# A loading form, a matmul order and some fillers in a four-layer token mixer

## The chip, the cores and the metric

The program runs on all 8 cores of one Trainium2 chip. Each core does the same work on 2 of the 16 images and exchanges nothing with the others. The metric is the device time of the slowest core in microseconds. A kernel's time is the median of several runs.

The engines have short names here. PE is TensorE (PEld its weight loads), DVE is VectorE, ACT is ScalarE, POOL is GpSimd and SP is SyncE, whose queue issues nearly all DMAs. PSUM is the memory that PE writes to, in eight banks; SBUF is the memory that all engines work from.

## The reference, cut to what matters

```python
h = tokens(x)                                  # 64x64 images cut into 16 patches, layer norm, projection to 192
h = concatenate([h, txt], axis=1)              # 16 + 128 = 144 tokens of width 192 per image
h = h + attention_1(layernorm(h))              # 12 heads, causal mask
h = h + attention_2(layernorm(h))              # 12 heads; a gated low-rank part (8 experts, top 2) is added to q, k, v
h = h + attention_3(layernorm(h))              # two softmaxes per head, the second taken off with a learned weight
h = h + experts(layernorm(h))                  # 8 routed experts (top 2) and a shared one, width 384, silu
```

Every attention has its own projection from 192 to 3 x 192 (queries, keys, values), with a bias in the first two and none in the third. The first two mix the tokens of an image. The third, as its reshapes stand in the kernel, mixes the heads within a token, and its stage is called mixing here.

## The kernel before, in words

A core holds 2 x 144 = 288 tokens. The width of 192 is kept as two chunks of 96 rows (R = 96, C = 2), with a 97th row of ones where a bias has to be added. The instruction order of each engine is written out by hand, one block per engine, and the engines wait for one another through counting semaphores. An engine's instructions run in the order in which they stand; an instruction that waits holds all behind it.

**DMA.** The SP block issues the loads at the start, layer after layer: constants and token weights, the first projection `w_qkv[0]`, and then for each layer the list `layer[l]`. Ahead of the lists of the second and third layer it issues the raw weights of experts 0 and 1 (`raw_in`). Weights that have a bias row are tensors of 97 rows. For the first two layers line 352 loads 96 of these rows and the bias row comes by a small load of its own. The third layer's `w_qkv[2]` is loaded by line 355 as it is declared, with 97 rows; its last row is not read by any instruction. After the lists, the raw weights of experts 2 to 8 are loaded into two buffers in turn, each after the expert that used the buffer has been split.

**POOL.** It splits the weights of the first five experts into a rounded part and a rest: `rounded(e)` (copies, lines 407 to 410), then `rests(e)` (subtractions, lines 385 to 388 and 396). It starts after the first layer's keys are there, waits for the raw weights of each expert, and with expert 2 it waits, ahead of its last subtractions, for `adrep`, a copy of the low-rank products. ACT rounds expert 3.

**Layer norm between the layers.** PE sums the squares (line 1142), issues 7 fillers, and waits for DVE's inverse square root (lines 648 to 655, eight small operations, each waiting for the one before). PE then spreads the result over the rows (line 1125) and DVE scales (line 755).

**Fillers.** `keep_clock(n, bk)` (line 1034) issues n matmuls of 128x512 over a constant into PSUM bank bk. Nobody reads the result.

**Second layer's attention.** After the projections and their low-rank part (line 1169), PE waits for the copies of the queries and keys (`q1_ready`, `q_ready`, `kbd_ready`), then runs the first scores of image 0, the values of image 0, further scores, the values of image 1, and so on. `values_in` has two parts: one for the 128 first keys (reads `y` and the low-rank product `ad`), and one for the last 16 tokens (reads `yrep` and `adrep`). Each has four matmuls over the width (line 1181) and two over the low rank (line 1184). DVE in its order takes the maxima of image 0 (line 801), copies the values (lines 791 and 794), spreads the queries (line 718) and takes the maxima of image 1; ACT takes the exponentials. Later DVE normalises the tail's weights (line 826) and forms its tail products (line 830).

**End of mixing.** PE sums the products of heads and values (`sum_values`, line 1370) per third of the tokens and half of the width. ACT copies each sum out, and `mix_project` (line 1379) projects it into banks 6 and 7. For the last third DVE first halves the number of products (line 317, semaphore `halves_done`). Then follow `mean_of_product(3)` (line 1133), the sums of squares for the fourth layer norm (line 1420), the router's products (line 1429) and the experts (lines 1446 to 1465).

Of the kernel before, what the change touches and what calls it, by code (L numbers as in the profile page):

```python
# [30 lines left out]
C, R = 2, 96  # L31
# [54 lines left out]
def program(nc, a, out):  # L86
    ctx = ExitStack()
    with ctx:
# [9 lines left out]
        def full(t):  # L98
            return t[tuple(slice(None) for _ in t.shape)]
# [230 lines left out]
        @block.sync  # L330
        def _(sp):
            sp.dma_start(tok_x, a["tok_x"]).then_inc(ld_x, 16)
            sp.dma_start(tok_gb, a["tok_gb"]).then_inc(ld_x, 16)
            sp.dma_start(btok, a["btok"]).then_inc(ld_text, 16)
            for i in range(NW):
                sp.dma_start(wtok[:, i * KW:(i + 1) * KW], a["wtok"][:, i * KW:(i + 1) * KW]).then_inc(ld_w[i], 16)
                if i == 2:
                    sp.dma_start(full(const), a["const"]).then_inc(ld_const, 16)
            sp.dma_start(w_qkv[0][0:R], a["w_qkv0"][0:R]).then_inc(ld_qkv, 16)
            sp.dma_start(w_qkv[0][R:R + 1, 0], a["w_qkv0"][R:R + 1, 0]).then_inc(ld_qkv, 16)  # L340
            sp.dma_start(masks, a["masks"]).then_inc(ld_masks, 16)
            def raw_in(e):

                sp.dma_start(raw_a[:, e % 2], a["wgu_a"][:, e]).then_inc(ld_raw[e % 2], 16)
                sp.dma_start(raw_b[:, e % 2], a["wgu_b"][:, e]).then_inc(ld_raw[e % 2], 16)
                sp.dma_start(raw_d[:, e % 2], a["wdn"][:, e]).then_inc(ld_raw[e % 2], 16)

            for l in range(3):
                if l:
                    raw_in(l - 1)  # L350
                for t, n in layer[l]:
                    if t.shape[0] == R + 1 and l < 2:
                        sp.dma_start(t[0:R], a[n][0:R]).then_inc(ld_l[l], 16)
                    else:
                        sp.dma_start(full(t), a[n]).then_inc(ld_l[l], 16)
                for t, n in biases[l]:
                    sp.dma_start(t[R:R + 1, 0], a[n][R:R + 1, 0]).then_inc(ld_l[l], 16)
            for e in range(2, E1):
                sp.wait_ge(w_split, e - 1)
                raw_in(e)  # L360
            sp.wait_ge(b_ready, 1)
            sp.dma_start(out[DA:D], o_ab[0:DB, 1]).then_inc(stored, 16)
            sp.wait_ge(stored, 32)
# [664 lines left out]
        def _(pe):  # L1028
# [143 lines left out]
            def values_in(l, b, which=slice(0, 2)):  # L1172

                for m, lhs, lhs_ad, col in (
                        (128, lambda i, r: y[0:r, i, b * T:b * T + 128], ad[:, b * T:b * T + 128], 0),
                        (R, lambda i, r: yrep[0:r, i, b].rearrange("p n h -> p (n h)"),
                         adrep[:, b].rearrange("p n h -> p (n h)"), D))[which]:
                    dst = ps[0:m, VALUE_BANKS[b], col:col + D]
                    for i in range(C):
                        r = rows(i)  # L1180
                        ins = mm(dst, lhs(i, r), w_qkv[l][0:r, i, 2 * D:3 * D], start=i == 0,  # L1181
                                 stop=i == C - 1 and l == 0)
                    if l == 1:
                        ins = mm(dst, lhs_ad, lora_b[:, 2 * D:3 * D], start=False, stop=True)
                if which.stop == 2:
                    ins.then_inc(v_done, 1)
# [78 lines left out]
            for l in range(2):  # L1265
                if l == 1:
                    layernorm(l)
                    pe.wait_ge(ld_l[l], loads[l])
                    for c in range(C):
                        pe.wait_ge(y_ready, 2 * l + c + 1)  # L1270
                        for i in range(NT):
                            r = rows(c)
                            ins = mm(ps[0:TR, GATE_LOGITS + i, 0:NE], y[0:r, c, i * TR:(i + 1) * TR],
                                     w_gate[0:r, c, :], start=c == 0, stop=c == C - 1)
                    ins.then_inc(logits_done, 1)
                    for c in range(C):
                        ins = mm(ps[:, LORA, 0:N], lora_a[:, c, :], y[0:R, c, :], start=c == 0, stop=c == C - 1)
                    ins.then_inc(down_lora, 1)
                    project(l, 1, 0)
                    project(l, 1, 1).then_inc(k_done, 1)  # L1280
                    project(l, 0, 0)
                    pe.wait_ge(disp_ready, 1)
                    for i in range(NT):
                        ins = tr(ps[:, DISPATCH, i * TR:(i + 1) * TR],
                                 disp_x[:, i, :, :].rearrange("p e r -> p (e r)"), ident[0:TR, 0:TR])
                    ins.then_inc(disp_done, 1)
                    project(l, 0, 1).then_inc(q_done, 1)
                    pe.wait_ge(ad_ready, 1)
                    project_lora(1).then_inc(k_done, 1)
                    project_lora(0).then_inc(q_done, 1)  # L1290
                    pe.wait_ge(adrep_ready, 1)
                pe.wait_ge(yrep_ready, l + 1)
                if l == 1:
                    pe.wait_ge(q1_ready, 1)
                pe.wait_ge(q_ready, l + 1)
                pe.wait_ge(kbd_ready, l + 1)
                scores_a(l, 0, 0)
                if l == 0:
                    pe.wait_ge(ld_l[0], loads[0])
                    for n in range(2):  # L1300
                        for c in range(C):
                            ins = mm(ps[R:R + 1, 7, n * D + c * R:n * D + (c + 1) * R], b_out[:, n, c:c + 1],
                                     ident[0:R, 0:R], start=True, stop=True)
                    ins.then_inc(bias_done, 1)
                values_in(l, 0)
                pe.wait_ge(k_ready, 2 * l + 1)
                scores_a(l, 0, 1)
                values_in(l, 1)
                pe.wait_ge(v_ready, G * l + 1)
                if l == 1:  # L1310
                    pe.wait_ge(kbd_ready, 3)
                scores_a(l, 1, 0)
                pe.wait_ge(v_ready, G * l + 2)
                pe.wait_ge(bias_copied, 2)
                scores_a(l, 1, 1)
                transposes_a(l, 0, 0)
                scores_a(l, 0, 2)
                scores_b(l, 0)
                transposes_a(l, 0, 1)
                transposes_a(l, 1, 0)  # L1320
                scores_a(l, 1, 2)
                scores_b(l, 1)
                transposes_a(l, 1, 1)
                transposes_a(l, 0, 2)
                keep_clock(3, bank(0, VALUES))
                transposes_b(l, 0)
                transposes_a(l, 1, 2)
                values(l, 0, 0)
                transposes_x(l, 0)
                if l == 0:  # L1330
                    keep_clock(3, bank(1, VALUES))
                transposes_b(l, 1)
                if l == 0:
                    keep_clock(1, bank(1, VALUES))
                transposes_x(l, 1)
                values(l, 0, 1).then_inc(pv_done[0], 1)
                for c in range(C):
                    ins = values(l, 1, c)
                ins.then_inc(pv_done[1], 1)
                pe.wait_ge(w_centred, C * (l + 1))  # L1340
                for b in range(G):
                    pe.wait_ge(o_ready[b], l + 1)
                    for c in range(C):
                        for i in range(C):
                            ins = mm(ps[0:R, bank(b, c), 0:T], w_c[0:rows(i), i, c * R:(c + 1) * R],  # L1345
                                     o[0:rows(i), i, image(b)], start=i == 0, stop=i == C - 1)
                    ins.then_inc(proj_done, 1)
# [57 lines left out]
            sum_values(1, 1)  # L1405
            mix_project(1, 0)
            mix_project(1, 1)
            pe.wait_ge(halves_done, 2)
            sum_values(2, 0, H // 2)
            mix_project(2, 0)  # L1410
            pe.wait_ge(halves_done, 3)
            sum_values(2, 1, H // 2)
            mix_project(2, 1)


            mean_of_product(3)
            for c, r in ((0, DA), (1, DB + 1)):
                pe.wait_ge(sq_done, 2 * 3 + c + 1)
# [172 lines left out]
```

## Time and profile before

| what | us |
|---|---|
| median of 3 runs | 200.75 |
| lowest and highest run | 199.84, 213.93 |
| profiled execution, its own time | 201.5 |
| its span on the slowest core (core 4) | 199.7 |
| span of the other cores | 195.0 to 198.1 |
| PE busy in the span | 185.7 (93%) |
| DVE busy | 138.6 (69%) |
| ACT busy | 79.8 (40%) |
| POOL busy | 47.9 (24%) |

The span runs from the first to the last instruction of a core; the rest of an execution's time lies around it. A busy share is an average over stages that have different limits. Matmuls are pipelined, and a matmul's shown end includes its way through the array, so that the next one starts before it; the distance between starts is what one costs in a row.

### The profile page before, as it was taken

Reading aid. Unit: us, or ns where it says so; the run is one execution under the profiler, and the core shown is the slowest. Engines: PE = TensorE matmul, PEld = TensorE weight load, DVE = VectorE, ACT = ScalarE, POOL = GpSimd, SP = SyncE. Lnnn points to the kernel's source line nnn. Section 1 sums busy time; section 2 is a strip of 40 time slices with the busy share of each in tenths; the row PEclk is TensorE's granted clock in tenths of the full one; section 3 lists DMA queues with packets and bytes.
Section 4 is the critical chain, followed back from the end, with each engine's and each line's share of the span. In section 5 each row is a group of like instructions: output and inputs, shape, how many; then the busy total and the mean of one; then the engine's idle time right before and its main releaser. Section 6 shows DMA issues by size and latency. Waiting matters only on the chain.

```text
span 199.7 us, 3747 instructions; the slowest of 8 cores (195.0 to 199.7 us)
## 1 busy us (share of the span) xinstructions
PE 185.7 (93%) x1387; PEld 149.6 (75%) x1387; DVE 138.6 (69%) x351; ACT 79.8 (40%) x264; POOL 47.9 (24%) x100
## 2 busy tenths in 40 slices
PE   7894999999979999899999999999999999999992
PEld 2461476686956565667859899867999999999991
DVE  0685357779357557784579999836759987998572
ACT  2040134697114143973531011024437654673430
POOL 6000007998192498920000000000030000000001
PEclk9999699999999999999999999999699999999999
DMA  5999992271600064251000000000000344000001
GB/s 142 259 303 265 292 268 87 67 209 43 233 7 0 0 213 143 81 170 52 2 0 3 0 0 3 0 0 3 0 0 0 92 155 191 3 0 0 3 2 44
DMA packets 7578, 16.66 MB, mean 83 GB/s; under 512 B 1509, under 2 KB 2725, under 8 KB 7560
## 3 DMA queue, kind: packets, MB, share of 16 engines
q1 hardware_dynamic: 7000, 16.08, 26.6%
q10 hardware_dynamic: 560, 0.34, 0.7%
q8 instruction: 11, 0.18, 0.4%
q14 instruction: 7, 0.06, 0.1%
HBM read 16.19 MB, written 0.22 MB: 82 GB/s over the span
## 4 chain that ended last, share of the span: by engine, by line
PE 68%; DVE 16%; DMA 7%; SPq 2%; ACT 2%; issue 2%; POOLq 0%; DVEq 0%
DMA work<-in_wtok 7%; PE ps L1446 4%; PE ps L1449 4%; PE ps L1450 4%; PE ps L1448 4%; PE ps L1447 4%; PE ps L1370 3%; PE ps L1355 3%; PE ps L1197 3%; PE ps L1181 3%; PE ps L1260 2%; PE ps L1088 2%; PE ps L1345 2%; DVE work L325 2%; PE ps L1362 2%; PE ps L1163 2%
## 5 line engine op out<-in xcount | busy, mean ns | idle before, releaser
L1034 PE MATMUL ps<-filler 128*128 128x512 bf16 x73 | 22.8, 429 | 2.4 <-POOL ones_d L371 1.3
L595 ACT ACTIVATE work<-ps 128x288 f32<-128x288 f32 x27 | 11.1, 412 | 25.6 <-PE ps L1450 25.5
L495 ACT ACTIVATE work<-ps,nmax 128x128 f32<-128x128 f32 (+1 forms) x48 | 18.4, 529 | 6.8 <-DVE nmax L801 6.8
L977 DVE TENSOR_TENSOR work<-work,ps 128x288 f32<-128x288 f32 x24 | 10.8, 452 | 8.9 <-ACT work L595 7.4
L1446 PE MATMUL ps<-y_hi,wa_hi 128*128 128x288 f32 x54 | 16.9, 312 | 0.0
L1449 PE MATMUL ps<-y_hi,wb 128*128 128x288 f32 x54 | 16.3, 303 | 0.0
L1448 PE MATMUL ps<-y_hi,wa_lo 128*128 128x288 f32 x54 | 16.3, 302 | 0.0
L1447 PE MATMUL ps<-y_lo,wa_hi 128*128 128x288 f32 x54 | 16.3, 302 | 0.0
L1450 PE MATMUL ps<-y_lo,wb 128*128 128x288 f32 x54 | 16.3, 302 | 0.0
L424 POOL TENSOR_TENSOR work<-work,mean 128x288 f32<-128x288 f32 (+1 forms) x2 | 1.6, 834 | 61.0 <-DVE work L979 61.0
L1034 PEld LDWEIGHTS ps<-filler 128*128 128x128 bf16 x73 | 7.5, 111 | 10.5 <-issue 5.6
L979 DVE TENSOR_TENSOR work<-work,ps 128x288 f32<-128x288 f32 x27 | 12.2, 453 | 1.8 <-PE ps L1450 0.7
L396 POOL TENSOR_TENSOR wb<-raw_b,wb 64x192 fp32r<-64x192 f32 x20 | 11.2, 592 | 7.1 <-DVE adrep L866 6.8
L983 DVE TENSOR_TENSOR hid_lo<-work,hid_hi 128x288 fp32r<-128x288 f32 x27 | 12.2, 450 | 0.1
L427 POOL TENSOR_TENSOR work<-work 64x288 f32<-64x288 f32 x1 | 0.8, 785 | 47.7 <-DVE work L1022 47.7
L407 POOL CAST wa_hi<-raw_a 128x384 fp32r<-128x384 f32 x8 | 4.2, 522 | 32.5 <-DVE work L724 27.0
L495 ACT ACTIVATION_READ_ACCUMULATOR work<-ps,nmax 128x1 f32 x48 | 11.8, 247 | 0.0
L601 ACT CAST hid_hi<-work 128x288 fp32r<-128x288 f32 x27 | 11.5, 426 | 0.7 <-DVE work L979 0.7
L1370 PE MATMUL ps<-const,work 96*96 96x96 f32 x120 | 11.2, 249 | 0.3 <-DVE work L325 0.3
L385 POOL TENSOR_TENSOR wa_lo<-raw_a,wa_hi 128x192 fp32r<-128x192 f32 x20 | 11.2, 593 | 0.5 <-POOL wb L396 0.2
L1370 PEld LDWEIGHTS ps<-const,work 96*96 96x96 f32 x120 | 10.7, 165 | 0.6 <-DVE work L325 0.5
L1448 PEld LDWEIGHTS ps<-y_hi,wa_lo 128*128 128x128 f32 x54 | 10.6, 196 | 0.0
(281 smaller groups left out, 481.4 us busy)
## 6 DMA issues: line engine op xcount, KB each, us to landing
raw_a<-in_wgu_a SPq DMA_DIRECT2D x9, 384.0 KB, 3.7
raw_b<-in_wgu_b SPq DMA_DIRECT2D x9, 384.0 KB, 4.2
work<-in_wtok SPq DMA_DIRECT2D x5, 576.0 KB, 10.2
raw_d<-in_wdn SPq DMA_DIRECT2D x9, 288.0 KB, 6.0
w_qkv<-in_w_qkv SPq DMA_DIRECT2D x2, 432.0 KB
work<-in_tok_x SPq DMA_DIRECT2D x1, 480.0 KB, 3.5
w_qkv<-in_w_qkv SPq DMA_DIRECT2D x1, 436.5 KB
w_out<-in_w_out SPq DMA_DIRECT2D x2, 144.0 KB, 14.2
```

Source lines behind the costliest of these rows:

```text
L385: tt(wa_lo[:, s, n, f], raw_a[:, r, n, f], wa_hi[:, s, n, f].bitcast(F32), ALU.subtract)
L495: ins = fn(pa[:, b, hh // HC, 0:KEYS[l], hh % HC], src, ACT.Exp, bias=nmax[:, b, hh:hh + 1], accum_out=total[:, b, hh:hh + 1])
L601: copy(hid_hi[:, j % 4], u_hid[:, j % 4]).then_inc(hidhi_ready, 1)
L979: tt(u_hid[:, i], (t_hid if e else s_hid)[:, i], ps[:, up_bank, 0:N], ALU.mult).then_inc(up_used, 1)
L983: tt(hid_lo[:, j % 4], u_hid[:, j % 4], hid_hi[:, j % 4].bitcast(F32), ALU.subtract)\
L1034: mm(ps[:, bk, :], full(filler), filler[:, :].unsqueeze(1).to_broadcast([128, 4, 128]), start=True, stop=True)
L1370: ins = mm(ps[0:R, 2 * i + c, 0:TR], prod[i][:, b * D + c * R:b * D + (c + 1) * R], ident[0:TR, 0:TR], start=b == 0, stop=b == terms - 1)
L1446: mm(dst, wa_hi[:, s, n, cols], y_hi[:, 0], start=True, stop=False)
L1447: mm(dst, wa_hi[:, s, n, cols], y_lo[:, 0], start=False, stop=False)
L1448: mm(dst, wa_lo[:, s, n, cols], y_hi[:, 0], start=False, stop=False)
L1449: mm(dst, wb[:, s, n, cols], y_hi[:, 1], start=False, stop=False)
L1450: mm(dst, wb[:, s, n, cols], y_lo[:, 1], start=False, stop=True).then_inc(done, 1)
```

## The change

Three edits. The load of the third projection's weights takes the form with 96 rows, as for the other layers, and the 97th row, unused, is no longer loaded. In the second layer PE computes the first part of image 0's values (the 128 first keys) ahead of the waits for queries and keys, and the second part at the old place. At the end of mixing six fillers are put between the sums and the projections, and ahead of the mean of the product.

```diff
                 for t, n in layer[l]:
-                    if t.shape[0] == R + 1 and l < 2:
+                    if t.shape[0] == R + 1:
                         sp.dma_start(t[0:R], a[n][0:R]).then_inc(ld_l[l], 16)
                     else:
                         sp.dma_start(full(t), a[n]).then_inc(ld_l[l], 16)
...
                 pe.wait_ge(yrep_ready, l + 1)
                 if l == 1:
+                    values_in(l, 0, slice(0, 1))
                     pe.wait_ge(q1_ready, 1)
                 pe.wait_ge(q_ready, l + 1)
                 pe.wait_ge(kbd_ready, l + 1)
...
-                values_in(l, 0)
+                values_in(l, 0, slice(l, 2))
                 pe.wait_ge(k_ready, 2 * l + 1)
...
             mix_project(1, 1)
+            keep_clock(1, 1)
             pe.wait_ge(halves_done, 2)
             sum_values(2, 0, H // 2)
+            keep_clock(1, 1)
             mix_project(2, 0)
+            keep_clock(2, 1)
             pe.wait_ge(halves_done, 3)
             sum_values(2, 1, H // 2)
+            keep_clock(1, 1)
             mix_project(2, 1)
+            keep_clock(1, 1)
             mean_of_product(3)
```

## Rows read from the trace of the kernel before

**Rows 1.** List of cores: span and mean granted clock of each.
```profile
core 0: 195.1 us, clock 0.999
...
core 4: 199.7 us, clock 0.983
```

**Rows 2.** Timeline, DMA queue of SP: start, duration, issue.
```profile
20.94 0.30 SPq L355 DMA_DIRECT2D w_qkv<-in_w_qkv  x1
```

**Rows 3.** Windows: length, engines' busy time, granted clock, DMA share, GB/s.
```profile
20.94:30.00 9.06, 8.99 (x53) 5.45 (x49) 4.38 (x24) 2.55 (x8) 0.00 (x0) 0.87 1.01 278
...
46.00:50.00 4.00, 3.90 (x48) 2.90 (x48) 3.72 (x12) 2.62 (x9) 3.35 (x7) 1.00 0.06 26
```

**Rows 4.** Timeline, POOL, expert 2: start, duration, [idle before, releaser].
```profile
54.28 0.50 POOL L407 CAST wa_hi<-raw_a 128x384 fp32r<-128x384 f32 x1 [4.85 <-DMA raw_d<-in_wdn]
...
56.96 2.23 POOL L385 TENSOR_TENSOR wa_lo<-raw_a,wa_hi 128x192 fp32r<-128x192 f32 x4
...
60.38 0.59 POOL L388 TENSOR_TENSOR db<-raw_d,db 128x192 fp32r<-128x192 f32 x1
```

**Rows 5.** Timeline, DVE: inverse square root, first and last operation, second and third layer.
```profile
57.39 0.16 DVE L648 TENSOR_SCALAR rs<-ps 96x3 int32<-96x3 int32 x1 [1.46 <-PE ps L1142]
...
59.84 0.19 DVE L655 SCALAR_TENSOR_TENSOR rs<-rt,rs 96x3 f32<-96x3 f32 x1
...
97.95 0.16 DVE L648 TENSOR_SCALAR rs<-ps 96x3 int32<-96x3 int32 x1 [1.46 <-PE ps L1142]
...
99.28 0.16 DVE L655 SCALAR_TENSOR_TENSOR rs<-rt,rs 96x3 f32<-96x3 f32 x1
```

**Rows 6.** Timeline, PE, second layer norm.
```profile
57.22 1.67 PE L1034 MATMUL ps<-filler 128*128 128x512 bf16 x7
60.08 0.45 PE L1125 MATMUL ps<-const,rs 96*96 96x96 f32 x3 [1.19 <-DVE rs L655]
```

**Rows 7.** Timeline, PE and DVE, second layer's first scores and values.
```profile
67.37 2.10 PE L1169 MATMUL ps<-ad,lora_b 128*96 128x288 f32 x8
...
70.18 0.38 PE L1034 MATMUL ps<-filler 128*128 128x512 bf16 x1 [0.70 <-DVE q L877]
...
71.17 0.92 PE L1181 MATMUL ps<-w_qkv,y 97*128 97x192 f32 x4
...
72.26 0.81 PE L1181 MATMUL ps<-w_qkv,yrep 97*96 97x192 f32 x4
...
76.49 0.42 DVE L791 COPY va<-ps 128x96 f32<-128x96 f32 x2 [1.39 <-PE ps L1184]
```

**Rows 8.** Timelines, DVE's tail products in both layers, POOL's last subtractions.
```profile
48.55 0.99 DVE L830 TENSOR_TENSOR work<-pb,const 96x96 f32<-96x96 f32 x2
...
83.86 2.26 POOL L396 TENSOR_TENSOR wb<-raw_b,wb 64x192 fp32r<-64x192 f32 x4
...
86.36 0.42 DVE L830 TENSOR_TENSOR work<-pb,const 96x96 f32<-96x96 f32 x2
```

**Rows 9.** Timeline, PE and DVE, end of mixing.
```profile
127.19 1.23 PE L1370 MATMUL ps<-const,work 96*96 96x96 f32 x12
128.41 0.76 DVE L317 TENSOR_TENSOR work<-work 96x576 f32<-96x576 f32 x1
...
128.75 0.69 PE L1379 MATMUL ps<-o,w_c 96*128 96x96 f32 x4 [0.33 <-ACT o L572]
...
129.27 1.21 PE L1370 MATMUL ps<-const,work 96*96 96x96 f32 x12
```

**Rows 10.** Windows, core 4: the clock is the number ahead of the DMA share.
```profile
120.00:139.00 19.00, 17.74 (x155) 15.15 (x154) 13.52 (x31) 3.69 (x12) 0.00 (x0) 1.00 0.00 1
...
139.40:142.80 3.40, 3.40 (x17) 3.40 (x16) 2.36 (x9) 1.87 (x4) 0.00 (x0) 0.50 0.00 0
```

**Rows 11.** Timelines, DVE: the fourth layer norm's start on core 4, then on core 0.
```profile
133.47 0.16 DVE L648 TENSOR_SCALAR rs<-ps 96x3 int32<-96x3 int32 x1 [1.12 <-PE ps L1420]
...
129.83 0.16 DVE L648 TENSOR_SCALAR rs<-ps 96x3 int32<-96x3 int32 x1 [1.12 <-PE ps L1420]
```

## The prediction, made before the changed kernel was run

> **What bounds the kernel now.** I read four views in this order. The list of cores says which core sets the time: core 4, span 199.7 us, while core 0 needs 195.1 [rows 1]. The profiled execution took 201.5 us, so 1.8 us lie around the span; it is 0.75 us above the median of 200.75, and I make the sum on 201.5 and move it to the median at the end. The chain of waits on the page then shows that PE is busy or just behind DVE nearly all the way, so only what stands on PE's in-order queue, or on a DVE operation that PE waits for, can move the end. Then the issue times of the DMA queue and the DMA share by window show the third projection's weights: issued at 20.94, and from 46 to 50 us the core's 16 engines are at a share of 0.06 with 26 GB/s [rows 2, 3]. A share of 0.06 is one engine of sixteen. Last, the timelines of POOL, DVE and PE show who pays.
>
> **Step 1: weights as 96 rows.** The number of DMAs stays the same, and so does the work of the SP queue: one issue of 0.30 us [rows 2], off the path. The 97-row load sits on one engine, and the weights of expert 2, issued behind it, have their share of that engine queued behind it. POOL therefore idles 4.85 us, until 54.28, before it rounds expert 2 [rows 4]. Its two-input subtractions start at 56.96 and end at 60.97 (60.38 + 0.59) [rows 4], right over DVE's inverse square root of the second layer, which takes from 57.39 to 60.03, that is 2.64 us; the same eight operations in the third layer, with POOL idle, take from 97.95 to 99.44, 1.49 us [rows 5]. PE waits for them: seven fillers start at 57.22 and end at 58.89, then 1.19 us idle, then the spread at 60.08 [rows 6].
>
> With 96 rows over all engines the expert weights are there when POOL asks. POOL's whole block moves 4.85 us earlier: the subtractions run from 52.11 to 56.12, before 57.39. The chain then takes 1.49 and ends at 58.88, and the spread starts near 58.97, 0.09 us behind the fillers: a gain of 60.08 - 58.97 = 1.11 us. Bounds: above 1.19, the whole wait; below a loss of 0.57, if POOL's earlier block now slows DVE work on the path between 49.4 and 56.1 as it slows a pair of tail products (0.99 for 0.42, [rows 8]). That end is far: what DVE does there are outputs and residuals read from PSUM, with PE busy beside them. I take 1.11: from 20.94 to 30 us, where the 96-row weights of the second layer are among the loads in flight, the share is 1.01 at 278 GB/s [rows 3], so a load of that form is nearer to "spread" than to "one engine". What is late next is the filler block itself, at 58.89.
>
> The Trainium skill, page DMA: Bandwidth & Descriptors, section "Why a DMA increments its semaphore by 16 and not by 1", says that a load runs on the largest count of engines up to 16 that divides its row count on both sides, so 97 rows give one engine and 96 give sixteen. The share of 0.06 agrees for 97; by that rule the load does leave the one engine, and the term is 1.11 with no case left in which POOL still waits for it.
>
> **Step 2: half of image 0's values first.** PE ends the low-rank products of the projections at 69.47 (67.37 + 2.10) and idles 0.70 us until 70.18, waiting for DVE's copy of the queries [rows 7]. The moved half is six matmuls, four from 71.17 and two behind them; the other half starts at 72.26, so it costs 72.26 - 71.17 = 1.09 us. It needs neither the queries nor the keys, so it can start at once. If it overlaps the end of the products as the two halves overlap now, it ends at 70.40 and the first scores come 0.22 us later than today; if it starts only at 69.47 and ends with its own drain (1.25 us), they come 0.54 later. Everything on PE behind the second half comes 1.09 minus that earlier: 0.87 or 0.55, and I take 0.7. Who gains is DVE: it idles 1.39 us at 76.49 for the values of image 1 [rows 7], and behind that wait in its queue stand the spread queries, the maxima of image 1, and through them the exponentials. The wait this adds is a delayed first maximum of 0.2 to 0.5 us, with DVE idle around it.
>
> Part of it is lost later. POOL's last subtractions run from 83.86 to 86.12, anchored to the low-rank copy, not to the scores. DVE's two tail products start at 86.36, just behind, and take 0.42 us together; under POOL, in the first layer, the pair took 0.99 [rows 8]. Moved 0.7 us earlier, the first of them falls under POOL and costs about half of 0.99 - 0.42, 0.25 us. Step 2 gives 0.7 - 0.25 = 0.45. Bounds: 0.87 above; below, a loss of 0.54 if the delayed scores turn out to set the end.
>
> **Step 3: six fillers.** Seven of them take 1.67 us [rows 6]; with a last one of 0.38, as a single one takes [rows 7], the distance from one to the next is (1.67 - 0.38)/6 = 0.21 us. Place by place: one before the sums that start at 127.19 on PE's own pace: 0.21. One before the product at 128.75, where PE idles 0.33 for ACT's copy [rows 9]: hidden, 0. Two before the sums at 129.27: DVE's last halving ends at 129.17 (128.41 + 0.76), so PE is there at the same moment as its data and both fillers are on the path: 0.43. One in front of the second such wait: 0. One ahead of the mean of the product, PE's own pace: 0.21. Together four of six, 0.85 us. Without ACT's copies the two hidden ones would cost 0.43 more. Bounds: 0.43, if DVE's halvings had slack for half of it, and six whole fillers, 6 x 0.38 = 2.3.
>
> What they could give back is the clock. On core 4 it was granted at 0.50 from 139.40 to 142.80, the lower level of 1.2 GHz [rows 10], at the start of the experts. From the fourth layer norm to the end core 4 takes 199.7 - 133.47 = 66.2 us, core 0, without a drop, 195.1 - 129.83 = 65.3 [rows 1, 11]: the drop costs 0.9 us. But right ahead of it PE ran the router's products of eight columns each, and the place of the new fillers, around 129.27, lies ten microseconds before the drop, in a stretch with the clock at 1.00 throughout [rows 9, 10]. I count nothing for it. The Trainium skill, page TensorE: Matmul & The Clock Gate, section "Terms", puts the penalty at the throttled time times one minus the ratio: 3.4 x 0.5 = 1.7 us. The 0.9 of the rows decides, since the first experts wait for the router's weights as well.
>
> **Sum.** -1.11 - 0.45 + 0.85 = -0.7 us on core 4: 201.5 becomes 200.8, and at the median 200.75 becomes 200.0.
>
> **Rivals.** *The fillers hold the clock up* (0.22): then 0.9 more goes on the slowest core, and the median is 199.1. For it: the drop is on the core that sets the time; against: core 0 does the same work without a drop of that cost, so it seems to hang on when the stretch falls, and the fillers leave the stretch right ahead of the drop as it is. *The load does not free POOL in time, or the slowest core is one whose chain POOL missed* (0.16): step 1 gives 0, and -0.45 + 0.85 = +0.4, 201.15. For it: the overlap of POOL and DVE is an accident of some microseconds [rows 4, 5]. *Slower, the fillers at full price* (0.10): each of the six, at the end of mixing, holds the next matmul back for its whole 0.38 us, since each stands in front of a wait or a change of operands; 2.3 - 1.56 = +0.75, 201.5. It decides from 0.26 us a filler on; against it is the distance of 0.21 among seven in a row.
>
> **Chances and range.** The forecast has 0.52. Runs of the kernel before lie from 0.9 below the median (199.84) to 0.75 above it (the profiled 201.5). The forecast then spans 199.1 to 200.9, the clock rival reaches down to 198.2, the other two up to 202. Leaving out a tenth at each end gives 198.5 to 201.7. Two per cent, about what a measurement of this kernel can tell from no change, is 4.0 us: below 196.7 needs three times the sum of gains (0.05), above 204.8 more than all fillers at full price with no gain (0.03), and 0.92 lies between.
>
> **What would show it.** Step 1: no share of 0.06 between 46 and 50 us, POOL's rounding of expert 2 without a wait, and the second layer's square root in about 1.5 us with PE's spread directly behind its fillers. Step 2: no idle time in front of the first scores' filler, DVE's wait for image 1's values ending 0.7 us earlier relative to the low-rank products, and the tail products longer. Step 3: the stretch from the last halving to the fourth layer norm longer by 0.85, with clocks as they were. I am wrong if the clock at the experts' start stays full on all cores, if the fillers stretch mixing by over 1.5 us, or if PE's wait of 1.19 is still there.

## The result, and the profile after

The changed kernel takes 199.15 us (median of 10 runs, lowest 198.03), the kernel before 200.82 us in the same session (median of 10, lowest 199.84). The ratio is 0.9913 with a 95% interval of [0.9885, 0.9942], a gain of 1.75 us (200.82 x 0.0087) between 1.2 and 2.3. The forecast was 200.0, a gain of 0.7. The time lies in the range, but the gain is more than twice the one worked out, so a step of the sum is wrong in size. In some executions of either kernel one core or a whole die has a lower mean clock and the time is several per cent longer; the ratios leave these out. The profiled execution took 198.4 us on a span of 196.6.

List of cores, changed kernel (span, mean granted clock):

```profile
core 0: 196.6 us, clock 0.991
...
core 4: 195.7 us, clock 1.000
```

The slowest core is another one than in [rows 1], and the cores now lie closer together, from 194.2 to 196.6 us. So I cut every core's span at the same instructions and compare stage by stage. "Core 4 before" and "core 0 after" are the slowest cores of the two profiles; behind them stand the values of all eight cores.

| stage, from one named instruction to another (us) | core 4 before | core 0 after | all cores before | all cores after |
|---|---|---|---|---|
| start to the end of the token projection | 22.21 | 21.05 | 19.5 to 22.2 | 19.4 to 21.1 |
| to the second layer norm's L648 | 35.19 | 35.47 | 34.60, two 35.1 to 35.2 | 34.73, one 35.47 |
| L648 to the end of `adrep` (L866) | 10.20 | 9.06 | 9.40 to 10.20 | 9.06 on all |
| to the first maximum (L801) | 3.69 | 3.81 | 3.69 | 3.81 |
| to image 1's first maximum | 7.65 | 6.30 | 7.2 to 7.8 | 6.3, two 5.65 |
| to the third layer norm's L648 | 19.01 | 19.40 | 18.8 to 19.4 | 19.2 to 19.4 |
| to the last halving of mixing (L317) | 31.22 | 31.23 | 31.22 | 31.23 |
| to the fourth layer norm's L648 | 4.30 | 5.06 | 4.30 | 5.06 |
| to the end | 66.25 | 65.23 | 65.25 or 66.3 | 65.25 or 66.3 |

The spans of the two slowest cores differ by 3.1 us. Of this, -1.16 is the time at which their loads came and -1.02 a drop of the clock at the experts' start that one of the two cores happened to have and the other not; both appear in either kernel on some cores. So does a drop at the start: the values of 35 us in the second row belong to cores whose clock was granted at 0.50 from 20 to 22 us, core 4 before and core 0 after among them; it makes +0.15 of the difference. What belongs to the change are the rows in the middle: -1.14, +0.12, -1.35, +0.39 and +0.76, and +0.13 in the second row on the cores that had 34.60. Together that is -1.1 us.

**Step 1.** The issues on SP's queue, then a window of DMA (length, busy times, granted clock, DMA share, GB/s), then POOL, DVE and PE around the second layer norm; all of core 0 of the changed kernel.

```profile
21.11 0.52 SPq L353 DMA_DIRECT2D w_qkv<-in_w_qkv  x1
21.67 1.28 SPq L355 DMA_DIRECT2D w_mix<-in_w_mix  x1
```

```profile
46.00:50.00 4.00, 3.93 (x54) 2.67 (x57) 3.35 (x10) 2.74 (x10) 3.75 (x9) 1.00 0.07 7
```

```profile
48.58 0.50 POOL L407 CAST wa_hi<-raw_a 128x384 fp32r<-128x384 f32 x1 [0.17 <-POOL wb L396]
...
51.30 2.24 POOL L385 TENSOR_TENSOR wa_lo<-raw_a,wa_hi 128x192 fp32r<-128x192 f32 x4
...
54.74 0.60 POOL L388 TENSOR_TENSOR db<-raw_d,db 128x192 fp32r<-128x192 f32 x1
```

```profile
48.70 0.50 DVE L819 COPY work<-inv 128x192 f32<-128x192 f32 x1
...
56.52 0.16 DVE L648 TENSOR_SCALAR rs<-ps 96x3 int32<-96x3 int32 x1 [1.46 <-PE ps L1142]
...
57.85 0.16 DVE L655 SCALAR_TENSOR_TENSOR rs<-rt,rs 96x3 f32<-96x3 f32 x1
```

```profile
56.34 1.67 PE L1034 MATMUL ps<-filler 128*128 128x512 bf16 x7
58.07 0.45 PE L1125 MATMUL ps<-const,rs 96*96 96x96 f32 x3
```

POOL no longer waits 4.85 us for expert 2 [rows 4] but 0.17, and its subtractions end at 55.34, over a microsecond ahead of L648. The square root takes 1.49 us (56.52 to 58.01) instead of 2.64 [rows 5], and PE's spread follows its fillers without a wait [rows 6]. What is new is L819: POOL's roundings now start while DVE copies, the copy takes 0.50 us where it takes 0.26 on core 0 of the kernel before. That fits the 0.13 us of the second row of the table, though no run isolates it.

**Step 2.** PE, then DVE, core 0 of the changed kernel.

```profile
65.36 2.10 PE L1169 MATMUL ps<-ad,lora_b 128*96 128x288 f32 x8
67.30 0.82 PE L1181 MATMUL ps<-w_qkv,y 97*128 97x192 f32 x4
...
68.28 0.38 PE L1034 MATMUL ps<-filler 128*128 128x512 bf16 x1
```

```profile
73.59 0.42 DVE L791 COPY va<-ps 128x96 f32<-128x96 f32 x2 [1.39 <-PE ps L1184]
...
74.25 1.51 DVE L718 TENSOR_TENSOR qbd<-q,const 96x96 f32<-96x96 f32 x4
```

```profile
82.94 1.00 DVE L830 TENSOR_TENSOR work<-pb,const 96x96 f32<-96x96 f32 x2
```

The moved half starts at 67.30, inside the end of the low-rank products, and PE has no idle time ahead of the first scores' filler. That filler starts 2.92 us after L1169 started (68.28 - 65.36), against 2.81 in [rows 7]: 0.11 later. The tail products take 1.00 instead of the 0.42 of [rows 8], because POOL's last subtractions are still running.

**Step 3.** PE, end of mixing, core 0 of the changed kernel.

```profile
124.34 0.38 PE L1034 MATMUL ps<-filler 128*128 128x512 bf16 x1
124.56 1.18 PE L1371 MATMUL ps<-const,work 96*96 96x96 f32 x12
125.58 0.38 PE L1034 MATMUL ps<-filler 128*128 128x512 bf16 x1
126.06 0.69 PE L1380 MATMUL ps<-o,w_c 96*128 96x96 f32 x4
126.59 0.60 PE L1034 MATMUL ps<-filler 128*128 128x512 bf16 x2
127.02 1.18 PE L1371 MATMUL ps<-const,work 96*96 96x96 f32 x12
...
129.05 0.38 PE L1034 MATMUL ps<-filler 128*128 128x512 bf16 x1
```

Each filler on PE's own pace moves the next matmul by about 0.22 us (124.34 to 124.56, twice that from 126.59 to 127.02). The one at 125.58 lies in the wait for ACT's copy. The stretch is longer by 0.76 us on all eight cores, and the experts' start still loses the clock on four of them (66.3 us in the last row of the table). Windows around it, core 5 of the changed kernel:

```profile
134.00:136.00 2.00, 2.00 (x10) 2.00 (x10) 1.41 (x7) 1.43 (x2) 0.00 (x0) 0.54 0.03 8
136.00:140.00 4.00, 4.00 (x27) 4.00 (x26) 2.44 (x10) 1.96 (x6) 0.00 (x0) 0.80 0.00 0
```

**The question.** The stages explain a gain of about 1.1 us; the comparison says 1.75, and at least 1.2. Part of the gain may come in executions that the two profiles don't show.

### The profile page after: what moved, and what is told of

The parts are those of the page before. It is cut to its first block, busy times and chain, and to the rows that moved or that the text cites. A ratio compares the mean times of both kernels' runs of the same rounds, so it can differ in the third digit from the quotient of the medians.

```text
span 196.6 us, 3759 instructions; the slowest of 8 cores (194.2 to 196.6 us)
## 1 busy us (share of the span) xinstructions
PE 185.5 (94%) x1393; PEld 148.7 (76%) x1393; DVE 137.7 (70%) x351; ACT 79.8 (41%) x264; POOL 47.9 (24%) x100
## 4 chain that ended last, share of the span: by engine, by line
PE 68%; DVE 16%; DMA 6%; ACT 3%; SPq 3%; issue 2%; POOLq 0%; DVEq 0%
DMA work<-in_wtok 6%; PE ps L1452 4%; PE ps L1456 3%; PE ps L1455 3%; PE ps L1454 3%; PE ps L1453 3%; PE ps L1371 3%; PE ps L1356 3%; PE ps L1197 3%; PE ps L1181 3%; PE ps L1260 2%; PE ps L1088 2%; PE ps L1034 2%; PE ps L1346 2%; DVE work L325 2%; PE ps L1363 2%
## 5 line engine op out<-in xcount | busy, mean ns | idle before, releaser
L1034 PE MATMUL ps<-filler 128*128 128x512 bf16 x79 | 24.5, 420 | 1.7 <-POOL ones_d L371 1.3
L1034 PEld LDWEIGHTS ps<-filler 128*128 128x128 bf16 x79 | 8.1, 110 | 9.1 <-issue 3.9
L1452 PEld LDWEIGHTS ps<-y_hi,wa_hi 128*128 128x128 f32 x54 | 10.1, 188 | 0.5 <-DVE work L979 0.5
```

The costliest lines, as they stand in the source:

```text
L1034: mm(ps[:, bk, :], full(filler), filler[:, :].unsqueeze(1).to_broadcast([128, 4, 128]), start=True, stop=True)
L1452: mm(dst, wa_hi[:, s, n, cols], y_hi[:, 0], start=True, stop=False)
```

## The experiments

Theory A: the wait of PE ahead of L1125 costs more than its own length. In some executions of the kernel before, the granted clock falls behind it, and 96 rows take the wait and the drop away together. Rival B: step 1 is worth its 1.1 us, and the rest is step 2 or scatter. Rival C: the fillers give back clock. An edit shifts the numbers of the lines behind it: L720 in one kernel can be L718 of the kernel before.

| kernel | ratio to before | 95% interval |
|---|---|---|
| the change | 0.9913 | 0.9885 to 0.9942 |
| e1_rows: 96 rows alone | 0.9930 | 0.9891 to 0.9969 |
| e2_values: early values alone | 0.9951 | 0.9903 to 0.9998 |
| e3_fillers: six fillers alone | 1.0058 | 1.0023 to 1.0092 |
| e4_no_fillers: the change without fillers | 0.9892 | 0.9803 to 0.9981 |
| e11_no_fillers_2: the same, measured again | 0.9884 | 0.9816 to 0.9952 |
| e8_more_cover: before, with five more fillers over the square root | 0.9955 | 0.9909 to 1.0002 |
| e5_pool_held: the change, POOL put back over the square root | 0.9980 | 0.9945 to 1.0015 |
| e6_router_fillers: fillers among the router's products instead | 0.9863 | 0.9813 to 0.9913 |
| e7_split_later: no fillers, fifth expert split later | 0.9796 | 0.9746 to 0.9846 |
| e9_rests_later: its subtractions later still | 0.9808 | 0.9754 to 0.9862 |
| e10_rests_router: e9 and e6 together | 0.9829 | 0.9765 to 0.9893 |

### Each part alone

**96 rows alone**

```diff
-                    if t.shape[0] == R + 1 and l < 2:
+                    if t.shape[0] == R + 1:
```

> The kernel before with the 96-row load alone. Theory (POOL's split of expert 2 moves out of DVE's way): from the second layer norm's start to the low-rank copy all eight cores take 9.06 us, as after the change, where the kernel before took 9.40 to 10.20; the square root takes 1.49 us on all; up to the second layer norm 0.13 us more on each core. The late cores gain most (10.20 - 9.06 - 0.13 = 1.0 us), so the time falls by 0.5 to 1.0 us, ratio 0.995 to 0.9975. Rival (the gain of the change was the second step's and the start's scatter): ratio within 0.999 to 1.001.

The gain is 1.4 us (201.08 x 0.007; 0.6 to 2.2). L648 to `adrep` takes 9.06 us on all eight cores, the later stages are as before, and 3 of 8 cores lose the clock at the experts' start. In the stages that is 0.2 to 1.0 us, by the core (9.40 to 10.20 less 9.06, less 0.13); the ratio again says more, though its interval begins at 0.6.

**Early values alone**

```diff
                 if l == 1:
+                    values_in(l, 0, slice(0, 1))
                     pe.wait_ge(q1_ready, 1)
...
-                values_in(l, 0)
+                values_in(l, 0, slice(l, 2))
```

> The kernel before with the early half of image 0's values alone. Theory (as read from the trace after): from the low-rank copy to the first maximum 0.12 us more, from there to image 1's first maximum 0.9 to 1.3 us less, from there to the third layer norm up to 0.4 us more, in all 0.4 to 0.8 us less on each core; ratio 0.996 to 0.998. Rival (it only gains together with the earlier split of expert 2, since DVE's spread of the queries ran faster by luck of POOL's phase): 0.2 us or less, ratio over 0.999.

The gain is 1.0 us (0.0 to 2.0), barely clear of none. The second layer's stages are those of the full change: 3.81, 6.28 and 19.40. But this kernel still loads 97 rows and runs the same work as the kernel before up to the second layer norm, and there its profile shows what the first one did not. L648 to `adrep` takes 9.54, 9.93, 10.14, 11.68, 9.91, 13.64, 13.06 and 11.32 us on cores 0 to 7. Core 5, DVE, PE and windows:

```profile
55.28 0.46 DVE L649 TENSOR_TENSOR rt<-rs 96x3 f32<-96x3 f32 x1
55.78 0.15 DVE L650 TENSOR_TENSOR rt<-rt,ps 96x3 f32<-96x3 f32 x1
...
56.16 0.55 DVE L652 SCALAR_TENSOR_TENSOR rs<-rt,rs 96x3 f32<-96x3 f32 x1
...
67.80 0.45 DVE L863 TENSOR_TENSOR ad<-down_x,ps 128x288 f32<-128x288 f32 x1 [4.30 <-PE ps L1284]
```

```profile
54.91 1.67 PE L1034 MATMUL ps<-filler 128*128 128x512 bf16 x7
57.86 0.45 PE L1125 MATMUL ps<-const,rs 96*96 96x96 f32 x3 [1.27 <-DVE rs L655]
...
58.94 1.42 PE L1273 MATMUL ps<-w_gate,y 97*96 97x8 f32 x12 [0.20 <-DVE y L755]
```

```profile
58.00:62.00 4.00, 3.80 (x21) 2.90 (x21) 3.15 (x11) 0.94 (x2) 2.15 (x5) 0.71 0.00 0
62.00:66.00 4.00, 4.00 (x9) 2.34 (x9) 1.39 (x4) 1.79 (x4) 0.00 (x0) 0.50 0.00 0
66.00:70.00 4.00, 4.00 (x19) 2.65 (x18) 1.11 (x4) 0.00 (x0) 1.13 (x3) 0.94 0.02 4
```

PE waits 1.27 us for the slowed square root, runs on with fillers and twelve products of eight columns each (L1273), and from about 60 to 66 us its clock is granted at 0.50, the lower of its two levels, 1.2 GHz. PE is busy all that time and DVE waits 4.30 us for it, where it waits 1.21 us in the changed kernel. Against core 4 of the kernel before, which waited 1.19 us and kept its clock, the stretch is 13.64 - 10.20 = 3.4 us longer.

**Six fillers alone**

```diff
+            keep_clock(1, 1)
             pe.wait_ge(halves_done, 2)
             sum_values(2, 0, H // 2)
+            keep_clock(1, 1)
             mix_project(2, 0)
+            keep_clock(2, 1)
...
```

> The kernel before with the six fillers alone. Theory (four of the six on the path, no effect on the clock): the stretch from DVE's last halving to the fourth layer norm grows from 4.30 to 5.06 us on all cores; from there to the end the cores show the same two lengths, 65.3 and 66.3 us, and some cores still the longer one; ratio 1.003 to 1.005. Rival (they hold the clock up): all cores at 65.3, and the ratio 0.996 to 1.0.

1.2 us slower (0.5 to 1.8). The last halving to the fourth layer norm takes 5.06 us instead of 4.30; six of eight cores show 66.3 us from there to the end, more than before, not fewer. This kernel too is the kernel before up to the second layer norm, and two of its cores have the drop there: 13.19 us on core 4, 11.63 on core 7. So the drop belongs to the kernel before and not to the early values. Rival C falls.

**The change without fillers**, twice, because the first interval was wide:

> The changed kernel without its six fillers, that is steps 1 and 2. Theory: 0.76 us less than the changed kernel, ratio to the kernel before 0.986 to 0.989 where the changed kernel had 0.991. Rival (the fillers earn their cost through the clock): ratio 0.991 or above, with more cores at the long length of 66.3 us from the fourth layer norm to the end than the four of eight of the changed kernel.

> The changed kernel without its six fillers, in five rounds beside the other two. My theory: the fillers cost 0.76 us on every core and give nothing back, so this kernel has stage times of 9.06, 3.81, 6.28 and 19.40 us and a ratio between 0.985 and 0.991 to the kernel before, 0.4 to 0.8 us below the changed kernel and above the one with the subtractions held by 1.0 to 1.4 us. Rival: the fillers keep the slowest core from a drop in some executions, and the ratio is 0.991 or more, no better than with them.

The ratios are 0.9892 and 0.9884, against 0.9913 with the fillers. The mixing stretch is back at 4.30 us on all cores and the other stages are unchanged. Over all profiles, 12 of the 24 cores with the six fillers have the long experts' stage, and 26 of the 64 cores with neither these nor the router's. The better ratio by 0.2 to 0.3% fits 0.76 us (0.38%), but the intervals overlap: the cost is shown by the stage, not by the ratio.

### What the wait of PE costs

**More cover.** The kernel before, 97 rows, with 12 fillers over the square root:

```diff
-                keep_clock(7, 1)
+                keep_clock(12, 1)
```

> The kernel before, with its 97-row load, and 12 fillers in place of 7 in the second layer's norm, so that PE has work up to about the end of the slowed square root. Theory (the late expert weights slow the square root by up to 1.2 us, and the idle PE then sometimes loses its clock in the projections behind it, which is the larger part of what the 96-row load gives): no core takes more than 10.5 us from the second layer norm to the low-rank copy, where runs with the 97-row load showed 11.3 to 13.6 on some cores; cores on which the square root is undisturbed take 1.0 us more, about 10.1. Rival (those long stretches come from a late load itself): some cores still at 11 to 14 us.

PE and one window of core 5:

```profile
54.22 2.75 PE L1034 MATMUL ps<-filler 128*128 128x512 bf16 x12
56.81 0.41 PE L1125 MATMUL ps<-const,rs 96*96 96x96 f32 x3
```

```profile
58.00:62.00 4.00, 4.00 (x25) 3.11 (x25) 3.11 (x12) 2.45 (x6) 1.65 (x4) 1.00 0.00 0
```

The square root is still slow (1.77 to 2.57 us), but PE no longer waits. The stretch takes 9.89 to 10.14 us on all cores, no less than in the profile of the kernel before (9.40 to 10.20), and none loses its clock there. The ratio of 0.9955 is then what the kernel before gains without the drop, less what the five fillers cost where PE waited little: 0.9 us on the slowest core, between 0 and 1.8. As the interval just touches 1, the price of the drop in the time of the kernel is not shown by this run.

**POOL put back.** The full change, with POOL's subtractions of expert 2 held until the squares of the second layer norm are formed:

```diff
             def rests(e):
+                if e == PAUSED:
+                    pool.wait_ge(sq_done, 4)
```

> The changed kernel with POOL held back, ahead of expert 2's subtractions, until the squares of the second layer norm are there; the load stays at 96 rows. Theory (what the load gives comes through POOL's time alone): the square root takes 2.1 to 2.8 us again, and from the second layer norm to the low-rank copy the cores take 9.9 to 10.3 us, or 11 to 14 where the clock falls; the gain of the load, 1.4 us in the time of the slowest core, is gone, ratio to the kernel before 0.998 to 1.003. Rival (the load itself, or the DMA queue behind it, was the price): 9.06 us as before and ratio 0.991.

POOL of core 0, then a window of core 4:

```profile
54.29 2.23 POOL L387 TENSOR_TENSOR wa_lo<-raw_a,wa_hi 128x192 fp32r<-128x192 f32 x4 [4.48 <-ACT sq L465]
```

```profile
62.00:66.00 4.00, 4.00 (x9) 2.29 (x9) 1.73 (x5) 2.01 (x5) 0.00 (x0) 0.50 0.00 0
```

With the 96-row load in place and only POOL's phase restored, the square root takes 2.24 us on all cores, PE waits 0.80, and the stretch is 9.80 us on six cores, 11.49 on core 2 and 13.16 on core 4, both at a granted clock of 0.50. The ratio is 0.998 (0.9945 to 1.0015): most of the gain is gone. So what the load's form gives comes, as far as this ratio can tell, through POOL's phase.

All profiles together: PE waited 0.61 us or more ahead of L1125 on 26 cores (4 in the kernel before, 7 in e2_values, 7 in e3_fillers, 8 in e5_pool_held), and 8 of these lost the clock behind it. Where the wait was 0.44 us or less (6 cores of these kernels, all 8 of e8_more_cover, and the 64 cores of the eight kernels with 96 rows and POOL free, all at 9.06 us) none did. The mean granted clocks of all cores, in the executions that the ratios use, point the same way. In the four kernels in which PE waits, 103 of 552 cores are at 0.986 or less and 16 at 0.978 or less. In e8_more_cover and the six kernels with 96 rows, POOL free and no fillers at the router, 28 and 2 of 336 are. (In the profiles of these kernels, one drop leaves a core at 0.989 to 0.991, and a longer one or two drops at 0.973 to 0.983.)

So the wait costs more than its own length, as Theory A says, and Rival B, that step 1 is worth no more than its 1.1 us, doesn't fit. How much of the 1.75 us the drop makes up is open. So is the wait's part in the drop: on all eight cores the clock fell 0.7 to 1.8 us after the first of the eight-column products of L1273, which follow the wait. With a wait of 0.44 us or less these products did not bring it on any of 78 cores. The wait without them was never seen. Which of the 26 lose it is not settled: core 4 of the kernel before waited 1.19 us and kept its clock, core 7 of e2_values waited 0.63 and lost it.

### Where the clock at the experts' start hangs

**Router fillers.** The change without its six fillers, with two fillers each behind the router's products of the first and the second third of the tokens:

```diff
             for i in range(NT):
...
+                if i < NT - 1:
+                    keep_clock(2, 1)
```

> Steps 1 and 2 without the six fillers at the end of mixing, and with four fillers between the router's products instead, ahead of the experts. Theory (the drop of the clock at the experts' start hangs on the thin stretch of the router's products): 0.85 us longer there, but no core at the lower clock behind it, all eight at 66.1 us from the fourth layer norm to the end instead of 65.3 or 66.3; the slowest core gains only where it had the drop, ratio to the kernel before 0.986 to 0.991. Rival (the drop comes from something else): cores at 66.1 and at 67.1 us.

PE of core 5:

```profile
134.08 0.60 PE L1430 MATMUL ps<-w_router,work 128*96 128x8 f32 x4 [0.26 <-DVE work L755]
134.61 0.61 PE L1034 MATMUL ps<-filler 128*128 128x512 bf16 x2
135.05 0.52 PE L1430 MATMUL ps<-w_router,work 128*96 128x8 f32 x4
```

The fourth layer norm to the end takes 65.96 to 66.00 us on all eight cores: no core has the drop, and each pays 0.7 us. So the drop hangs on the stretch of eight-column products right ahead of it. The changed kernel's fillers end some five microseconds before that stretch, and the three that stand right in front of it in every kernel (131.30 on core 5 of the changed kernel) don't prevent the drop either:

```profile
131.30 0.81 PE L1034 MATMUL ps<-filler 128*128 128x512 bf16 x3
132.38 1.65 PE L1435 MATMUL ps<-w_router,work 128*96 128x8 f32 x12 [0.26 <-DVE work L755]
```

A slowest core with the drop (66.3) gains 0.3 us, one without it loses 0.7, and the ratio of 0.9863 can't be told from that without the four fillers (0.9884).

### A better place for POOL's last block

**Split later.** No fillers, and POOL begins the fifth expert only when DVE has formed image 0's tail products of the second layer:

```diff
+                    if e == SLOTS - 1:
+                        pool.wait_ge(lb_ready[0], 2)
                     rounded(e)
```

> Steps 1 and 2 without the fillers, and POOL starts on expert 4 only when DVE has formed the tail products of image 0 in the second layer. Theory (POOL's work beside DVE's two-input and SBUF-to-SBUF operations is what takes back part of the second step): from the first maximum to image 1's first maximum 5.6 us instead of 6.3, from there to the third layer norm 18.4 to 18.8 instead of 19.4, so 1.0 to 1.6 us less than without the hold, ratio 0.980 to 0.986. Rival (POOL's block only moves its harm to the later operations, or into the third layer norm's square root): the sum of the two stretches stays within 0.3 us of 25.7.

DVE of core 1:

```profile
72.73 0.86 DVE L720 TENSOR_TENSOR qbd<-q,const 96x96 f32<-96x96 f32 x4
...
82.99 0.64 DVE L828 TENSOR_SCALAR pb<-pb,inv_b 96x144 f32<-96x144 f32 x2
...
83.78 1.11 DVE L832 TENSOR_TENSOR work<-pb,const 96x96 f32<-96x96 f32 x2
```

The spread queries take 0.86 us instead of 1.51, and image 1's first maximum comes 5.65 us after image 0's instead of 6.29. But POOL's block now lies over image 1's tail (1.11 us the pair), and the rest of the layer takes 19.44 instead of 19.40. The stages gain 0.6 us, where 1.0 to 1.6 was expected: the block's collision moved to the next pair instead of going away. The ratio is 0.9796, the lowest of all; against 0.9892 and 0.9884 without the hold that is more than 0.6 us, but the intervals overlap.

**Subtractions later still.** As e7_split_later, the roundings in their place, the subtractions held for image 1's tail products:

```diff
             def rests(e):
+                if e == SLOTS - 1:
+                    pool.wait_ge(lb_ready[1], 2)
```

> The kernel with the split of the fifth expert behind image 0's tail (no fillers), with only its subtractions held further, until image 1's tail products of the second layer are formed; the roundings stay where they were. My theory: POOL's two-input subtractions, not its roundings, doubled DVE's tail products of image 1 (1.11 us the pair) and its scaling (0.64 instead of 0.49). Behind them the pair takes 0.42 again, and the stretch from image 1's first maximum to the third layer norm shrinks from 19.44 us by 0.6 to 0.8, with no other stretch changed. The subtractions then run from about 85 to 91.5 us, ahead of the third layer norm's square root near 93, which stays at 1.49. Median 0.6 us below that of the kernel it is built on. Rival one: the roundings slow DVE as well, the pair stays above 0.8 and the stretch shrinks by less than 0.3. Rival two: the block collides with the next thing DVE does (the normalised outputs or the square root above 2 us) and the stretch does not shrink at all.

DVE of core 1:

```profile
84.46 0.26 DVE L834 TENSOR_TENSOR work<-pb,const 96x96 f32<-96x96 f32 x1
84.87 0.26 DVE L834 TENSOR_TENSOR work<-pb,const 96x96 f32<-96x96 f32 x1 [0.15 <-issue]
...
85.30 0.69 DVE L823 COPY work<-inv 128x192 f32<-128x192 f32 x1
```

A miss: 19.28 us instead of 19.44, a gain of 0.16 where 0.6 to 0.8 was expected. The tail products are fast again (0.26 each), so the first half of the theory holds. But the subtractions start at 85.28, and the copy that PE waits for next takes 0.69 us where it took 0.39 in e7_split_later; the scaling is still 0.64 under the roundings. The ratio of 0.9808 can't be told from 0.9796.

**Both.** e9_rests_later with the four fillers of e6_router_fillers:

> The kernel with the subtractions held for image 1's tail, plus two fillers behind the router's products of the first and the second third (four in all). My theory: the clock at the experts' start hangs on the thin stretch of the router's products alone, so every core again takes 65.95 to 66.0 us from the fourth layer norm to the end, instead of 65.25 on some and 66.3 on others. On the median of the slowest core that is at most 0.3 us better than without these fillers, since some core without a drop is often the slowest by its late start: the same to 0.3 us faster. Rival: the early drop of the clock depends on what ran before the thin stretch, and with the second layer shortened some cores still show 66.3 or more; then the four fillers cost their 0.7 us and the kernel is 0.3 to 0.7 us slower than without them.

All eight cores show 65.96 to 66.00 us again, now with a shorter second layer ahead of it, so the finding on the router's products holds there too. The ratio of 0.9829 can't be told from 0.9808.

The kernel before and the changed kernel are both beaten by e7_split_later and e9_rests_later, whose intervals (up to 0.9846 and 0.9862) end below the changed kernel's 0.9885, measured in other sessions. By the stages, that is the six fillers left out (0.76 us) and the fifth expert split later (0.6 to 0.76 us).

## Why the prediction was right and wrong

**What bounds the kernel.** The reading held in that PE and DVE's square root were on the path. What failed is that I took one profiled execution for all: in [rows 6] core 4 waits 1.19 us and keeps its clock, and I priced the wait by its length.

**Step 1, the term that was mis-sized.** The prediction put -1.11 on core 4; that core's stretch was 10.20 and is 9.06, so the mechanism and the 1.1 us are right for that core, while a core whose square root POOL missed gains 0.34. The earlier POOL block costs 0.13 ahead of L648, in e1_rows too, between the bounds. Missing from the term is the clock: up to 3.4 us on a core in some executions, and by e8_more_cover some 0.9 us on the slowest core (0 to 1.8). With it the -1.1 of all stages would become -2.0, within the measured 1.2 to 2.3; the split between the two terms is no finer than these intervals. The upper bound of 1.19, "the whole wait", was no bound.

Two smaller slips stand in this step. The test "no share of 0.06 between 46 and 50 us" fails on core 0 (0.07, with 7 GB/s), although POOL's wait is gone: that share comes from the loads of expert 3, issued at 48.49. From 46 to 48 us the share there is 0.00, where core 4 of the kernel before has 0.07 with 28 GB/s, which fits the reading of one engine. And "so does the work of the SP queue" is wrong: the queue was held, and on five cores of the kernel before expert 2's loads were issued late by it, as the last section shows. So the form could delay POOL in two ways. On core 4, the one that the prediction read, these loads were not held; POOL waited 4.36 to 9.41 us by the core.

The Trainium skill, page GPSIMD Engine Reference, section "1. Specifications", says that GpSimd's SBUF interfaces are shared with VectorE, with contention for DVE instructions in a two-port mode or with two inputs from SBUF. The traces agree: of the small operations under POOL, L652 with two inputs from SBUF takes 0.55 us, L650 with one from PSUM 0.15 as ever. L819, a copy with one input from SBUF, is slowed too (0.50 for 0.26); no view here shows its mode. The price, two to over three times the duration, is this case's own number.

**Step 2, under-sized.** -0.45 was forecast, 3.69 + 7.65 + 19.01 became 3.81 + 6.30 + 19.40: -0.84 on the two cores compared. The delay of the first maximum is 0.12, less than the 0.2 to 0.5 expected; the loss at the tail products is 0.39 instead of 0.25. What I had not counted is L718, on core 4 of the kernel before:

```profile
77.16 1.85 DVE L718 TENSOR_TENSOR qbd<-q,const 96x96 f32<-96x96 f32 x4
```

1.85 us became 1.51, as its four operations meet another part of POOL's block; with POOL held off it takes 0.86 (e7_split_later). Less this 0.34, the matmul order itself gave 1.35 - 0.12 - 0.34 = 0.89, just above the upper bound of 0.87 and not at the 0.7 that I took: the moved half does overlap the end of the low-rank products.

**Step 3, right.** +0.85 forecast, +0.76 measured; the two fillers named as hidden are hidden. Clock credit 0 was right: the drop at the experts' start hangs on the router's products, and e6_router_fillers removes it there.

**The rivals.** "The fillers hold the clock up" did not happen, with four of eight cores at 66.3 us. "The load does not free POOL" did not happen on any core. "Fillers at full price" did not happen: 0.22 us each, not 0.38. The case that came, a gain near the upper end of step 1 and more, was none of them. On the price of a drop, the Trainium skill, page TensorE: Matmul & The Clock Gate, section "Terms", takes the throttled time times one minus the ratio. In the second layer of e2_values the windows hold 4 x 0.29 / 0.5 + 4 + 4 x 0.06 / 0.5 = 6.8 us at the lower level, 3.4 by that rule, and 3.4 was measured. At the experts' start of core 5 of the changed kernel they hold 2 x 0.46 / 0.5 + 4 x 0.20 / 0.5 = 3.4 us, 1.7 by the rule, and the measured cost is 1.07 (66.30 against 65.23 on core 0). The page agrees where PE sets the pace throughout; at the experts' start the measured 1.07 decides.

## What to carry to other kernels

A wait of the matmul engine in a stage that it bounds is not priced by its length alone: ask what the granted clock does behind it, in more than one execution and on every core, and take the other cores' profiles as further samples. Before a helper engine's block is moved, list what it will lie over next, since here each move of POOL freed one DVE operation and slowed another. Fillers belong inside the thin stretch ahead of the drop; some microseconds earlier they cost their time and hold nothing.

## What the runs showed of the hardware that was not expected

The 97-row load held SP's queue. On core 4 of the kernel before, the issue of the next load took 11.92 us, and on core 0 13.58; with 96 rows the same issue takes 1.28 on core 0 of the changed kernel and 0.44 on core 0 of e1_rows. On core 4 the queue was free again before expert 2's loads were due (40.20). On cores 0, 1, 2, 5 and 7 it was not, and these loads came 0.9 to 1.7 us later, measured from the first layer's L648. Core 4, then core 0 of the kernel before:

```profile
21.28 11.92 SPq L355 DMA_DIRECT2D w_mix<-in_w_mix  x1
```

```profile
20.31 13.58 SPq L355 DMA_DIRECT2D w_mix<-in_w_mix  x1
...
36.88 1.64 SPq L355 DMA_DIRECT2D e_bias<-in_e_bias  x1
38.56 1.35 SPq L344 DMA_DIRECT2D raw_a<-in_wgu_a  x1
```

And the clock fell while PE was at work: on core 5 of e2_values PE was idle from 56.59 to 57.86, with 1.00 granted in the window up to 58, and the lower level came in the next windows, in which PE hardly waited. The place where the time is lost lies behind the idle time that it goes with, and here as at the experts' start a run of eight-column products stands shortly before it.
